# Two turns of weighted sums behind two turns of scores, with three buffers for the weights, in a five-unit attention kernel on eight cores

## The chip, the cores and the metric

The kernel runs on one Trainium2 chip, on all eight of its NeuronCores, in one launch. Each core works on one of the eight sequences of the batch with a full copy of the weights; the cores exchange nothing. A core has a matrix engine (TensorE, PE in the profile; PEld are its weight loads), VectorE (DVE), ScalarE (ACT), GpSimd (POOL) and SyncE (SP), which here only issues transfers. Each engine takes its own instructions strictly as they stand in its program, and semaphores tie the engines together. The metric is the device time in microseconds (us) of the slowest core, and lower is better. Two executions of the kernel before took 560.38 and 566.91 us; their median is 563.64 us.

## What is computed

The reference is a chain of transformer pieces on x (8 sequences of 256 rows, 128 wide) with a context of 1601 rows per sequence. A first block L0 attends over the context with one head and mixes three experts. Then come five attention units with 16 heads of 8 elements, two of them followed by a perceptron. Cut to what matters for this case:

```python
x = L0(x, cond, ctx)                       # one-head attention over ctx, three experts, a gate
# L1: unit 0 self-attention, unit 1 cross-attention over ctx, perceptron 0
# L2: unit 2 self-attention, unit 3 cross-attention over ctx (mask), perceptron 1
# L3: unit 4 cross-attention over ctx
def unit(h, src, wq, wk, wv, wo):
    q, k, v = heads(h @ wq), heads(src @ wk), heads(src @ wv)     # 16 heads of 8
    w = softmax(einsum('bhqd,bhkd->bhqk', q, k) * 8 ** -0.5)      # keys: 256, or 1601 in a cross unit
    return einsum('bhqk,bhkd->bqhd', w, v).reshape(B, T, 128) @ wo
```

Each unit is preceded by a layer norm and followed by a residual sum.

## The kernel before

`plan()` writes one list of steps, `STEPS`, and each engine walks that list and issues its own part of every step. The list therefore is the order of the work on every engine.

**Jobs.** A unit is cut in four jobs (u, s, g): s is a half of the 256 queries, g a group of four head pairs. For a job of a cross unit (1, 3, 4) the 1601 keys are 13 tiles of 128 (the last has 65), which are called turns here. The code has these steps for a job:

- `max`: TensorE multiplies one head's 128 queries with 401 keys into a bank of `ring` (L1034), VectorE takes the row maximum (L1492). 32 of these make a job: 4 pairs, 2 heads, 4 chunks of keys. `ring` has three banks, used in turn by all steps of this kind; TensorE waits until the bank of three uses ago has been read.
- `neg`: VectorE joins the 32 maxima (L1394 to L1396), TensorE transposes the result (L1049), ScalarE copies it into the stacked queries (L1281), so that the scores come out with the maximum already taken off. The scores of a job wait for its `neg`.
- `scores` of a turn: four matmuls into one of the two buffers of `st` (L1056); ScalarE then takes the exponential of all 128x1024 numbers into a buffer of `probs` (L1288).
- `values` of a turn: eight matmuls in f32 that multiply the weights in `probs` with the values, which have a column of ones, into `ob` (L1077). The trace shows two records for each of the eight, so 16 for a turn.
- `take`: ScalarE copies `ob` out (L1293).

**Order in a cross unit before.** For each turn t the planner emits the scores of turn t+1, then `slot(SHARE / 2)`, then the values of turn t, then `slot(SHARE / 2)` again. A slot does three things. It advances the chains that wait in `pending` (`chain_steps`, a count of slots for each step). It takes one step from `extras` (projections of the context for later units). And it emits maxima of the next job, as many as the credit allows; a share of 3 for a turn gives three maxima. So a turn is scores, one maximum, values, two maxima. Where no maxima can be had (their queries aren't ready), only scores and values alternate.

**Chains.** When a half's last group is done, `chain(u, s)` is pending: spread, o_turn, project, and after units 1 and 3 turn, hidden and mlp_out of the perceptron, then turn, query and stack of the next unit. Maxima of the next unit's first job can be emitted once its `stack` is done. In units 1 and 3 the chain of half 0 runs beside the jobs of half 1; that of half 1 starts after the last job.

**Buffers.** `probs` has two buffers of 128x1024; `free_probs` lets ScalarE write one when the values of two turns earlier are done. `st` has two buffers and `ring` three banks, and neither number changes.

The self-attention units (0 and 2) have two turns to a job and an order of their own.

Of the kernel before, what the change touches and what calls it, by code (L numbers as in the profile page):

```python
# [83 lines left out]
SELF_PACE = 2  # L84

WAITED_MAXIMA = 3


def plan():
# [143 lines left out]
    def ahead(n):  # L233

        u = jobs[n][0]
        while any(step[0] == "ctx_values" and step[1] == u for step, _ in extras):
            emit(extras.pop(0)[0])
# [8 lines left out]
    for n, (u, s, g) in enumerate(jobs):  # L246
        same_unit = n + 1 < len(jobs) and jobs[n + 1][0] == u
        if u in SELF_UNITS:

            if s == g == 0:  # L250
                while not all(stacked(u, h, GROUPS - 1) for h in range(HALVES)):
                    slot(0, pace=0, extra=False)
                    if ("query", u, HALVES - 1) in done:
                        while add_biases:
                            emit(add_biases.pop(0))
                negs = [self_maxima()]
                emit(negs.pop(0))
                negs.append(self_maxima())
            for t in range(TILES[u]):
                score(n, t)  # L260
            if negs:
                emit(negs.pop(0))
            if maxima and maxima[0][0][0] == u:
                negs.append(self_maxima())
            slot(0, SELF_PACE, extra=False)
            for t in range(TILES[u]):
                emit(("values", u, s, g, t))
                slot(0, SELF_PACE, extra=False)
        else:
            while ("neg", u, s, g) not in done:  # L270
                some_maxima(WAITED_MAXIMA)
                slot(0, 2 if stacked(u, s, g) else 0, extra=stacked(u, s, g))
            credit[0] = 0
            ahead(n)
            score(n, 0)
            for t in range(TILES[u]):
                if t + 1 < TILES[u]:
                    score(n, t + 1)
                elif same_unit and ("neg", *jobs[n + 1]) in done:
                    score(n + 1, 0)  # L280
                slot(SHARE / 2)
                emit(("values", u, s, g, t))
                slot(SHARE / 2)
        emit(("take", u, s, g))
        if g == GROUPS - 1:
            pending.append([[k, step] for k, step in chain(u, s)])
# [105 lines left out]
def build(nc, A, out):  # L392
    with ExitStack() as ctx:
# [33 lines left out]
        chunk_max = sb("chunk_max", [128, GP, 2, CHUNKS])  # L427
        neg_max = sb("neg_max", [128, GP, 2])
        neg_cols = sb("neg_cols", [128, 128], BF16)
        probs = sb("probs", [128, 2, TURN])  # L430
        o_sums = sb("o_sums", [128, GROUPS, T])
        den_inv, o_rows, o_norm = sb("den_inv", [128, H]), sb("o_rows", [128, D]), sb("o_norm", [128, QH])
        hT = sb("hT", [128, 2 * E + 1, T])
# [331 lines left out]
        def _(pe):  # L765
# [137 lines left out]
            def proto_sums(step):  # L903
                c = step[1]
                scores = ("proto_scores", c)
                turn_is_read(pe, scores)
                turn_is_read(pe, last_of("proto_values"))
                if c == 0:
                    pe.wait_ge(ob_cleared, 1)
                for t in range(4 * c, min(4 * c + 4, CT)):  # L910
                    r = rows_in(t)
                    p = probs[0:r, PROBS_AT[scores] % 2, (t - 4 * c) * T:(t - 4 * c + 1) * T]
                    if t == min(4 * c + 4, CT) - 1:

                        pe.wait_ge(weights_summed, c + 1)
                    if t == CT - 1:
                        pe.wait_ge(weights_summed, PROTO_TURNS + 1)
                        for n in range(2):
                            pe.matmul(ob[:, T:2 * T], ones[:], weight_sums[:, n * T:(n + 1) * T], start=False,
                                      stop=(n == 1), skip_group_check=True)  # L920
                    ins = pe.matmul(ob[:, 0:T], v0[0:r, t, :], p, start=(t == 0), stop=(t == CT - 1),  # L921
                                    skip_group_check=True)
                ins.then_inc(values_done, 1)
# [136 lines left out]
            def values(step):  # L1060
# [12 lines left out]
                for par in range(2):  # L1073
                    for j in range(GP):
                        at = (2 * j + par) * QH

                        ins = pe.matmul(ob[32 * j:32 * j + VW, half(par)],  # L1077
                                        vx[VALUES_OF[u]][0:r, t, 2 * (GP * g + j) + par, :],
                                        probs[0:r, PROBS_AT[made] % 2, at:at + QH], start=(t == 0 and par == 0),
                                        stop=(t == TILES[u] - 1), skip_group_check=True)  # L1080
                ins.then_inc(values_done, 1)

# [54 lines left out]
        def _(act):  # L1137
# [52 lines left out]

            def free_probs(step):
                n = PROBS_AT[step]
                if n >= 2:
                    act.wait_ge(values_done, n - 1)
                return probs[:, n % 2, :]

            def proto_scores(step):
                c = step[1]
# [120 lines left out]
        def _(dve):  # L1319
# [90 lines left out]
            def proto_sums(step):  # L1410
                c = step[1]
                turn_is_read(dve, ("proto_scores", c))
                r, n = (128, TURN) if c < PROTO_TURNS - 1 else (LAST, (CT - 4 * c) * T)
                p, sums = probs[0:r, PROBS_AT[("proto_scores", c)] % 2, 0:n], weight_sums[0:r, 0:n]
                if c == 0:
                    dve.tensor_copy(sums, p).then_inc(weights_summed, 1)
                else:
# [205 lines left out]
```

## Time and profile before

| | us |
|---|---|
| two executions | 560.38 and 566.91, median 563.64 |
| span of the profiled execution (slowest core, number 4) | 557.7 |
| spans of the eight cores in it | 546.7 to 557.7 |
| TensorE busy | 444.0 (80%) |
| VectorE busy | 321.8 (58%) |
| ScalarE busy | 306.7 (55%) |
| GpSimd busy | 87.4 (16%) |

The span runs from the first to the last instruction of the core; the lower of the two times is 2.7 us above it and the median 5.9 us. A busy share is a mean over stages that differ. By the order of the steps and the times of the exponentials, the jobs of unit 1 lie at 171 to 273 us, those of unit 3 at 362 to 460 and those of unit 4 at 462 to 551.

### The profile page before, as it was taken

How to read it: one execution, taken by the hardware profiler on the slowest of the kernel's cores; microseconds unless marked ns; L12 is line 12 of the kernel's file. 1: busy time of each engine (PE TensorE's matmuls, PEld its weight loads, DVE VectorE, ACT ScalarE, POOL GpSimd, SP SyncE). 2: the span in 40 equal slices, each digit the busy share in tenths (PEclk: the TensorE clock that was granted, in tenths of full speed). 3: DMA queues.
4: the chain of work that ended last, by engine and by line, in shares of the span. 5: the costliest groups of instructions: out<-in, count | busy, mean ns of one | idle time of the engine just before them, and what ended most of it. 6: DMA issues, size and time to landing. Idle time of an engine off the chain costs nothing.

```text
span 557.7 us, 12291 instructions; the slowest of 8 cores (546.7 to 557.7 us)
## 1 busy us (share of the span) xinstructions
PE 444.0 (80%) x4866; PEld 288.5 (52%) x4866; DVE 321.8 (58%) x825; ACT 306.7 (55%) x428; POOL 87.4 (16%) x143
## 2 busy tenths in 40 slices
PE   0899796677678888788747768798897889888986
PEld 0557675545434545555435446455564556555554
DVE  4273356653486868631135438678885587668810
ACT  0331335555225666668525554566568766866585
POOL 5634006630000042220000000600002002200000
PEclk9999877968678999979856689899999999999999
DMA  7950000455100004450000000055500000000000
GB/s 196 321 173 0 1 0 1 122 61 71 17 0 2 2 1 121 74 109 26 1 2 0 2 1 1 10 128 68 65 2 3 1 1 2 1 2 2 7 2 6
DMA packets 7783, 22.41 MB, mean 40 GB/s; under 512 B 926, under 2 KB 3551, under 8 KB 7154
## 3 DMA queue, kind: packets, MB, share of 16 engines
q1 hardware_dynamic: 7728, 21.62, 17.8%
q8 instruction: 41, 0.67, 0.5%
q14 instruction: 14, 0.11, 0.1%
HBM read 17.79 MB, written 3.82 MB: 39 GB/s over the span
## 4 chain that ended last, share of the span: by engine, by line
PE 57%; DVE 12%; ACT 10%; DMA 10%; issue 6%; POOL 4%; SPq 1%; ACTq 0%
PE ob L1077 14%; PE ring L1034 12%; PE st L1056 11%; DMA k_stack<-k_scratch 6%; DVE chunk_max L1492 5%; PE st L782 5%; ACT probs L1288 3%; DMA ctx_rows<-in_ctx 2%; PE st L808 2%; PE ring L782 2%; PE st L816 1%; ACT q_stack L1281 1%; PE ob L921 1%; PE st L799 1%; PE ring L844 1%
## 5 line engine op out<-in xcount | busy, mean ns | idle before, releaser
L1492 DVE TENSOR_REDUCE chunk_max<-ring 128x1 f32<-128x401 f32 (+1 forms) x384 | 197.5, 567 | 60.9 <-PE ring L1034 55.3
L1288 ACT ACTIVATE probs<-st 128x1024 f32<-128x1024 f32 (+1 forms) x172 | 174.3, 1023 | 69.1 <-PE st L1056 67.8
L1034 PE MATMUL ring<-k_stack,q_stack 128*128 128x401 bf16 (+1 forms) x384 | 111.8, 345 | 14.3 <-DMA k_stack<-k_scratch 5.4
L1077 PE MATMUL ob<-probs,v_ones 128*16 128x128 f32 (+1 forms) x2752 | 112.9, 284 | 9.3 <-ACT probs L1288 4.4
L1056 PE MATMUL st<-q_stack,k_stack 128*128 128x256 bf16 (+1 forms) x624 | 94.9, 276 | 3.0 <-ACT q_stack L1281 1.1
L1077 PEld LDWEIGHTS ob<-probs,v_ones 128*16 128x16 f32 (+1 forms) x2752 | 62.6, 98 | 51.9 <-issue 32.3
L1056 PEld LDWEIGHTS st<-q_stack,k_stack 128*128 128x128 bf16 (+1 forms) x624 | 58.4, 99 | 29.4 <-issue 9.8
L1034 PEld LDWEIGHTS ring<-k_stack,q_stack 128*128 128x128 bf16 x384 | 29.7, 98 | 51.3 <-issue 39.4
L746 POOL TENSOR_TENSOR kf<-kf,k_parts 128x401 f32<-128x401 f32 (+1 forms) x12 | 11.4, 951 | 228.5 <-ACT k_parts L1146 228.5
L1281 ACT ACTIVATE q_stack<-ring 8x512 bf16<-8x512 bf16 x40 | 23.5, 588 | 25.1 <-PE ring L1049 24.7
L782 PE MATMUL st<-parts,const_bits 128*128 128x128 bf16 x336 | 29.6, 259 | 5.6 <-DVE parts L1519 3.4
L1498 DVE TENSOR_REDUCE chunk_max<-ring 128x2 f32<-128x512 f32 x32 | 20.4, 686 | 20.9 <-PE ring L1043 20.8
L1524 DVE RECIPROCAL den_inv<-ring 128x16 f32<-128x16 f32 x10 | 2.6, 256 | 50.1 <-PE ring L1089 50.0
L782 PEld LDWEIGHTS st<-parts,const_bits 128*128 128x128 bf16 x336 | 26.5, 119 | 9.3 <-issue 4.5
L1264 ACT ACTIVATE q_stack<-st 64x512 bf16<-64x512 f32 x32 | 18.9, 590 | 18.6 <-PE st L782 18.4
L760 POOL TENSOR_SCALAR root<-rstd,root 128x1 f32<-128x1 f32 x18 | 6.1, 340 | 137.7 <-DVE rstd L1341 136.5
L1049 PE MATMUL ring<-const_bits,neg_cols 128*128 128x128 bf16 x20 | 4.8, 242 | 24.0 <-DVE neg_cols L1396 24.0
L1043 PE MATMUL ring<-self_stack,q_stack 128*128 128x256 bf16 x64 | 13.0, 339 | 8.7 <-ACT q_stack L1281 7.9
L799 PE MATMUL st<-const,ctx_rows 128*128 128x128 f32 (+1 forms) x39 | 7.5, 367 | 14.4 <-DMA ctx_rows<-in_ctx 14.4
L1517 DVE TENSOR_TENSOR whole<-whole,parts 128x128 f32<-128x128 f32 x14 | 4.3, 304 | 24.2 <-ACT parts L1244 24.2
L1049 PEld LDWEIGHTS ring<-const_bits,neg_cols 128*128 128x128 bf16 x20 | 2.0, 98 | 29.8 <-DVE neg_cols L1396 29.8
L1293 ACT ACTIVATE o_sums<-ob 128x256 f32<-128x256 f32 x20 | 7.6, 381 | 16.5 <-PE ob L1077 16.4
(189 smaller groups left out, 518.8 us busy)
## 6 DMA issues: line engine op xcount, KB each, us to landing
k_stack<-k_scratch SPq DMA_DIRECT2D x36, 200.1 KB
k_scratch<-k_parts SPq DMA_DIRECT2D x3, 1200.8 KB, 5.3
main_weights<-in_weights_main SPq DMA_DIRECT2D x1, 2304.0 KB, 22.0
const_bits<-in_const_bits SPq DMA_DIRECT2D x1, 1536.0 KB, 26.5
k_stack<-in_weights_proto SPq DMA_DIRECT2D x1, 1408.0 KB, 17.5
k_stack<-in_weights_sequence SPq DMA_DIRECT2D x1, 1284.5 KB, 13.4
k_stack<-in_fixed_rows SPq DMA_DIRECT2D x6, 200.2 KB
ctx_rows<-in_ctx SPq DMA_DIRECT2D x1, 768.0 KB
```

The source lines that it names most:

```text
L746: link(pool.tensor_tensor(kf[:, at], kf[:, at], k_parts[:, 0, at], ALU.subtract))
L782: ins = pe.matmul(dst, lhs, rhs, start=(n == 0), stop=(n == len(pairs) - 1), skip_group_check=True)
L799: ins = pe.transpose(buf[:, at:at + r], ctx_rows[0:r, t, :], ident[0:r, 0:r])
L1034: pe.matmul(free_bank(step)[:, 0:n], q_stack[:, pair, par, half(s)], stack(u)[:, pair, c * MXW:c * MXW + n], start=True, stop=True).then_i ...
L1043: ins = pe.matmul(buf[:, par * T:(par + 1) * T], q_stack[:, pair, par, half(s)], stack(u)[:, pair, 0:T], start=True, stop=True, skip_group ...
L1056: ins = pe.matmul(buf[0:r, j * 2 * QH:(j + 1) * 2 * QH], stack(u)[:, GP * g + j, t * 128:t * 128 + r], q_stack[:, GP * g + j, :, half(s)], ...
L1077: ins = pe.matmul(ob[32 * j:32 * j + VW, half(par)], vx[VALUES_OF[u]][0:r, t, 2 * (GP * g + j) + par, :], probs[0:r, PROBS_AT[made] % 2, a ...
L1264: ins = act.activation(q_stack[at, pairs, par, half(s)], buf[at], ACT.Copy)
L1281: ins = act.activation(q_stack[at, GP * g:GP * (g + 1), par, half(s)], buf[at, 0:QH].unsqueeze(1).to_broadcast([MAXROWS, GP, QH]), ACT.Copy)
L1288: act.activation(p[0:r, :], buf[0:r, :], ACT.Exp, scale=SCALE8).then_inc(st_read, 1)
L1492: dve.tensor_reduce(chunk_max[:, j, par, c:c + 1], buf[:, 0:min(MXW, NC - c * MXW)], AX.X, ALU.max).then_inc(ring_read["dve"], 1)
L1498: dve.tensor_reduce(chunk_max[:, j, :, 0], buf.rearrange("p (s n) -> p s n", s=2), AX.X, ALU.max).then_inc(ring_read["dve"], 1)
```

## The change

In cross units the loop takes two turns at a time. For both, in order, the scores of the next turn and one slot of the whole share stand first; then come the values of both turns. With 13 turns to a job the last one stands alone. `probs` gets a third buffer, since the exponentials of two further turns are written before the values of a turn free its buffer.

```diff
+TOGETHER, PROBS = 2, 3
...
             score(n, 0)
-            for t in range(TILES[u]):
-                if t + 1 < TILES[u]:
-                    score(n, t + 1)
-                elif same_unit and ("neg", *jobs[n + 1]) in done:
-                    score(n + 1, 0)
-                slot(SHARE / 2)
-                emit(("values", u, s, g, t))
-                slot(SHARE / 2)
+            for t in range(0, TILES[u], TOGETHER):
+                both = range(t, min(t + TOGETHER, TILES[u]))
+                for k in both:
+                    if k + 1 < TILES[u]:
+                        score(n, k + 1)
+                    elif same_unit and ("neg", *jobs[n + 1]) in done:
+                        score(n + 1, 0)
+                    slot(SHARE)
+                for k in both:
+                    emit(("values", u, s, g, k))
...
-        probs = sb("probs", [128, 2, TURN])
+        probs = sb("probs", [128, PROBS, TURN])
...
             def free_probs(step):
                 n = PROBS_AT[step]
-                if n >= 2:
-                    act.wait_ge(values_done, n - 1)
-                return probs[:, n % 2, :]
+                if n >= PROBS:
+                    act.wait_ge(values_done, n - PROBS + 1)
+                return probs[:, n % PROBS, :]
```

The other places take the buffer `PROBS_AT[...] % PROBS` in place of `% 2`. The change adds no instruction and takes none away; it moves them, and lines of the changed kernel stand five further down (L1034 is L1039, L1056 is L1061, L1077 is L1082).

On TensorE, in the first job of unit 3's half 0 with the maxima of the next job, two turns stand so before (`ring` are maxima, `st` scores, `ob` values):

```order
L1034 MATMUL ring<-k_stack,q_stack 128x401 x2
L1056 MATMUL st<-q_stack,k_stack 128x256 x4
L1034 MATMUL ring<-k_stack,q_stack 128x398
L1077 MATMUL ob<-probs,v_ones 16x128 x8
L1034 MATMUL ring<-k_stack,q_stack 128x398
L1034 MATMUL ring<-k_stack,q_stack 128x401
L1056 MATMUL st<-q_stack,k_stack 128x256 x4
L1034 MATMUL ring<-k_stack,q_stack 128x401
L1077 MATMUL ob<-probs,v_ones 16x128 x8
```

And two turns of the changed kernel on the same engine, from one pair of values to the next:

```order
L1082 MATMUL ob<-probs,v_ones 16x128 x16
L1061 MATMUL st<-q_stack,k_stack 128x256 x4
L1039 MATMUL ring<-k_stack,q_stack 128x401 x3
L1061 MATMUL st<-q_stack,k_stack 128x256 x4
L1039 MATMUL ring<-k_stack,q_stack 128x401 x2
L1039 MATMUL ring<-k_stack,q_stack 128x398
L1082 MATMUL ob<-probs,v_ones 16x128 x16
```

The values and one block of scores now follow one another with no maximum between them, and the six maxima stand in two runs of three.

The second place is TensorE between the last job of unit 3 and the first of unit 4. Before, the last turns of unit 3's last job (`ob` and `st`), with maxima of unit 4 (`ring`) among them, and then at once the scores of unit 4's first job:

```order
L1077 MATMUL ob<-probs,v_ones 16x128 x8
L1034 MATMUL ring<-k_stack,q_stack 128x401 x3
L1077 MATMUL ob<-probs,v_ones 16x128 x8
L1034 MATMUL ring<-k_stack,q_stack 128x398 x2
L1056 MATMUL st<-q_stack,k_stack 128x256 x8
L1089 MATMUL ring<-const,o_sums 128x4x9 x4
L1077 MATMUL ob<-probs,v_ones 16x128 x8
```

The changed kernel there, from the last scores of unit 3 (65 keys) through `stack` (L787), spread, o_turn and project (L1094, L1101, L1108), and on in the same way:

```order
L1061 MATMUL st<-q_stack,k_stack 65x256 x4
L1082 MATMUL ob<-probs,v_ones 16x128 x16
L787 MATMUL st<-parts,const_bits 128x128 x12
L1039 MATMUL ring<-k_stack,q_stack 128x401 x3
L1082 MATMUL ob<-probs,v_ones 16x128 x8
L1039 MATMUL ring<-k_stack,q_stack 128x401 x3
L787 MATMUL st<-parts,const_bits 128x128 x12
L1094 MATMUL ring<-const,o_sums 128x4x9 x4
L1039 MATMUL ring<-k_stack,q_stack 128x398 x2
L1039 MATMUL ring<-k_stack,q_stack 128x401
L1101 MATMUL ring<-const,o_rows 128x128
L1039 MATMUL ring<-k_stack,q_stack 128x401 x3
```

All 32 maxima of unit 4's first job now stand behind the last scores of unit 3, with the whole chain of half 1 as far as mlp_out among them, and the scores of unit 4 begin behind those.

## Rows read from the trace of the kernel before

**Rows 1.** Cores: span and mean granted TensorE clock
```profile
core 4: 557.7 us, clock 0.900
```

**Rows 2.** Windows: stretch us, length, busy us of each engine (instructions), granted clock
```profile
150.00:171.00 21.00, 15.02 (x76) 7.68 (x74) 17.09 (x40) 6.22 (x12) 0.00 (x0) 0.81 0.00 1
...
435.60:460.40 24.80, 21.88 (x318) 13.36 (x318) 18.66 (x39) 17.12 (x21) 0.00 (x0) 1.00 0.01 1
...
445.00:455.00 10.00, 10.00 (x154) 5.84 (x146) 9.54 (x20) 6.46 (x7) 0.00 (x0) 1.00 0.01 2
```

**Rows 3.** Timeline, TensorE, a turn with maxima: start us, length us, what
```profile
204.82 0.63 PE L1077 MATMUL ob<-probs,v_ones 128*16 128x128 f32 x16
205.39 0.52 PE L1034 MATMUL ring<-k_stack,q_stack 128*128 128x401 bf16 x2
205.74 0.60 PE L1056 MATMUL st<-q_stack,k_stack 128*128 128x256 bf16 x4
206.18 0.33 PE L1034 MATMUL ring<-k_stack,q_stack 128*128 128x401 bf16 x1
206.44 0.63 PE L1077 MATMUL ob<-probs,v_ones 128*16 128x128 f32 x16
```

**Rows 4.** The first of those value blocks without its first four records
```profile
204.94 0.51 PE L1077 MATMUL ob<-probs,v_ones 128*16 128x128 f32 x12
```

**Rows 5.** Timeline, VectorE, maxima without a wait between them
```profile
158.35 2.97 DVE L1492 TENSOR_REDUCE chunk_max<-ring 128x1 f32<-128x398 f32 x6
```

**Rows 6.** Timeline, 165.7 to 166.1 us: TensorE held by a bank
```profile
165.21 1.05 DVE L1492 TENSOR_REDUCE chunk_max<-ring 128x1 f32<-128x401 f32 x2
...
165.92 0.33 PE L1034 MATMUL ring<-k_stack,q_stack 128*128 128x398 bf16 x1 [0.15 <-DVE chunk_max L1492]
```

**Rows 7.** Timeline: a maximum's matmul and the VectorE instruction that waited for it
```profile
168.52 0.33 PE L1034 MATMUL ring<-k_stack,q_stack 128*128 128x401 bf16 x1
...
168.89 0.57 DVE L1492 TENSOR_REDUCE chunk_max<-ring 128x1 f32<-128x401 f32 x1 [0.52 <-PE ring L1034]
```

**Rows 8.** Line L1492, all maxima of cross units: VectorE idle before them, us, times
```profile
  PE ring L1034: 55.3, 51
```

**Rows 9.** Timeline, ScalarE, turns without maxima (two exponentials to a row)
```profile
541.05 2.13 ACT L1288 ACTIVATE probs<-st 128x1024 f32<-128x1024 f32 x2 [0.16 <-PE st L1056]
543.34 2.13 ACT L1288 ACTIVATE probs<-st 128x1024 f32<-128x1024 f32 x2 [0.16 <-PE st L1056]
```

**Rows 10.** Timeline: the weight loads of values in the same turns
```profile
542.13 0.35 PEld L1077 LDWEIGHTS ob<-probs,v_ones 128*16 128x16 f32 x16 [0.29 <-ACT probs L1288]
```

**Rows 11.** Timeline, ScalarE, a `neg` among turns, then the end of unit 3
```profile
456.02 1.02 ACT L1288 ACTIVATE probs<-st 128x1024 f32<-128x1024 f32 x1 [0.59 <-PE st L1056]
...
459.38 1.02 ACT L1288 ACTIVATE probs<-st 65x1024 f32<-65x1024 f32 x1 [0.25 <-PE st L1056]
...
462.49 1.02 ACT L1288 ACTIVATE probs<-st 128x1024 f32<-128x1024 f32 x1 [0.68 <-PE st L1056]
```

**Rows 12.** Timeline: a `neg` with no turns beside it, to the first exponential
```profile
167.73 0.18 DVE L1394 TENSOR_REDUCE neg_max<-chunk_max 128x8 f32<-128x32 f32 x1
...
171.00 1.94 ACT L1288 ACTIVATE probs<-st 128x1024 f32<-128x1024 f32 x2 [1.13 <-PE st L1056]
```

**Rows 13.** Timeline, VectorE: spread, and project with the norm's start
```profile
463.74 0.26 DVE L1524 RECIPROCAL den_inv<-ring 128x16 f32<-128x16 f32 x1 [0.77 <-PE ring L1089]
464.03 0.29 DVE L1525 TENSOR_TENSOR o_rows<-ring,den_inv 128x128 f32<-128x128 f32 x1
...
466.95 0.29 DVE L1535 TENSOR_TENSOR x<-x,ring 128x128 f32<-128x128 f32 x1 [0.71 <-PE ring L1103]
...
468.26 0.15 DVE L1341 TENSOR_SCALAR rstd<-root 128x1 int32<-128x1 int32 x1
```

**Rows 14.** Timeline, ScalarE: hidden of perceptron 1, half 1
```profile
473.97 1.28 ACT L1302 ACT_TABLE_LOAD   x1
...
475.26 1.14 ACT L1302 ACTIVATE hT<-st,columns 128x128 f32<-128x128 f32 x4
```

More of the change, by code:

```diff
@@ L911, in proto_sums @@
                     r = rows_in(t)
-                    p = probs[0:r, PROBS_AT[scores] % 2, (t - 4 * c) * T:(t - 4 * c + 1) * T]
+                    p = probs[0:r, PROBS_AT[scores] % PROBS, (t - 4 * c) * T:(t - 4 * c + 1) * T]
                     if t == min(4 * c + 4, CT) - 1:
@@ L1078, in values @@
                                         vx[VALUES_OF[u]][0:r, t, 2 * (GP * g + j) + par, :],
-                                        probs[0:r, PROBS_AT[made] % 2, at:at + QH], start=(t == 0 and par == 0),
+                                        probs[0:r, PROBS_AT[made] % PROBS, at:at + QH], start=(t == 0 and par == 0),
                                         stop=(t == TILES[u] - 1), skip_group_check=True)
@@ L1413, in proto_sums @@
                 r, n = (128, TURN) if c < PROTO_TURNS - 1 else (LAST, (CT - 4 * c) * T)
-                p, sums = probs[0:r, PROBS_AT[("proto_scores", c)] % 2, 0:n], weight_sums[0:r, 0:n]
+                p, sums = probs[0:r, PROBS_AT[("proto_scores", c)] % PROBS, 0:n], weight_sums[0:r, 0:n]
                 if c == 0:
```

## The prediction

> **What bounds the kernel now.** I read the spans of the cores first (all comparisons below are for core 4, the slowest [rows 1]), then the windows, to see which engine has no room in which stage, and then the timeline of single turns, since the change does nothing but move work inside turns.
>
> The cross units have two kinds of turns. In the first the maxima of the next job run along. There a turn takes 1.61 us on TensorE, from one block of values at 204.82 to the next at 206.44 [rows 3]: the values block and the way out of it 0.57, two maxima 0.35, scores 0.44, one maximum and the way into the values 0.26. TensorE is busy 10.00 of 10 us in such a stretch [rows 2]. VectorE is close behind. Six maxima back to back span 2.97 us, each record being 0.56, so one follows the other after (2.97 - 0.56) / 5 = 0.48 us [rows 5], and three need 1.45 of the 1.61 us. ScalarE has 0.59 us free per turn [rows 11]. So TensorE sets the pace with a margin of only 10% over VectorE.
>
> In the second kind no maxima are left. Two turns take 543.34 - 541.05 = 2.29 us [rows 9], and the weight load of the values waits for the exponential [rows 10]: a loop through exponential, values, next scores and the exponential after them.
>
> **The change in turns without maxima.** Now scores, scores, values, values. The second block of values needs the exponential of its own turn; the next scores of that buffer's successor stand right behind it, and their exponential closes the same loop: exponential 1.02, values with the way out 0.57, scores 0.44 and the hand-over, 2.29 us for two turns as before. The saved switches end in a longer wait ahead of the second values. I take 0, with 0.28 per pair as the most it can give (two turns on TensorE alone: 2 x (0.57 + 0.44) = 2.02 and no wait).
>
> **The change in turns with maxima.** First TensorE alone. Inside a values block the quarters follow every 0.11 us (204.94 plus 0.51 less 0.28 puts the last at 205.17, two steps on [rows 4]), and the way out from there is 0.22. Two blocks in a row thus take 0.12 + 7 x 0.11 + 0.12 = 1.01 instead of 1.13, and one way in (0.26 against the 0.17 of a plain maximum) drops out. A pair would cost 3.22 - 0.20 = 3.02 us, and VectorE needs 6 x 0.48 = 2.9. That is the gain that can be had.
>
> But the order now holds, between the sixth maximum of one pair and the first of the next, the way in 0.26, two blocks of values 1.01 and scores 0.44: 1.71 us in which TensorE makes no maximum [rows 3, 4]. VectorE can bridge that only with what lies ready in the three banks of `ring`. Two latencies decide. A maximum that waits for TensorE starts 0.37 us after its matmul does [rows 7]. A matmul that waits for a bank starts 0.71 us after the VectorE instruction that reads this bank does (165.21 to 165.92) [rows 6]. Set the start of the sixth matmul to 0. It had to wait for the third maximum's bank, so VectorE began that one at -0.71 at the latest, and the sixth at -0.71 + 3 x 0.48 = 0.74; it is free for another at 1.22. The next pair's first matmul comes at 1.71 and its maximum at 2.08. VectorE is idle for 0.86 us in every pair. The backlog can't be larger, since three banks hold no more. TensorE then runs through matmuls two and three and the scores, and is held at the fourth until 2.08 + 0.71 = 2.79, the fifth until 3.27, the sixth until 3.76. So a pair takes 3.76 us against 3.22, 0.54 more. ScalarE is no bound: two exponentials of 1.02 fit, and the third buffer lets them run ahead.
>
> A rule of the Trainium skill speaks for the smaller number. Perfetto Trace Analysis, section Identifying Performance Opportunities, says that independent groups of matmuls should rotate through different PSUM banks, so that ScalarE or VectorE empties one while the next group runs. By this rule alone the rotation hides the maxima and a pair would cost 3.02 us, which is the first rival below. The rows go the other way only because the burst without maxima is longer than the banks can bridge; no row shows such a burst yet.
>
> How many pairs: each of the units 1, 3 and 4 has 4 x 32 maxima, those of its first job now stand alone, and 96 at six to a pair make 16 pairs. 48 x 0.54 = **+26 us**. A lone thirteenth turn costs about the same per turn. Some of it comes back: a `neg` among turns costs 3.36 - 1.61 = 1.75 us [rows 11], because TensorE waits while VectorE runs dry and restarts. Nine are left among pairs, where VectorE runs dry anyway. At best each saves the 0.86, together 8; at worst nothing. I take **-2**.
>
> **The step between units 3 and 4.** A turn now has one slot in place of two, so the chain of half 0 comes half as fast, and `stack` of unit 4 comes only with the last turns of unit 3. Before, the 32 maxima of unit 4's first job ran beside unit 3's last job, and 462.49 - 460.40 = 2.1 us after the end of its last exponential (459.38 + 1.02) unit 4's first exponential began [rows 11]. Now they stand alone:
> - VectorE works through 32 x 0.48 = 15.5 us. Among them stand spread (0.26 + 0.29) and twice the residual with the start of a norm, 466.95 to 468.41, 1.46 each [rows 13]: 3.5. Then `neg` and its way to the first exponential, 171.00 - 167.73 = 3.3 [rows 12]. Together 22.3, or 20.2 more than the 2.1.
> - Unit 3's last job took 24.80 us [rows 2] and loses its maxima: 13 turns at 1.14 are 14.9, and with mlp_out, turn, query and the two stacks of unit 4 I take 17.0. That is -7.8.
> - Unit 4's first job is rid of the chain as far as mlp_out. Its `hidden` alone holds ScalarE for two table loads of 1.28 and 1.14 [rows 14]. I take -3.0; VectorE covers that now with the maxima.
>
> Together **+9.4 us**, between +5 (stacks hidden, chain quite free) and +14 (TensorE held by the chain while VectorE runs dry). Other moves of chains and projections cost nothing: the keys of unit 3 come some three turns later, but unit 3 needs them over 100 us on. The third buffer adds no instruction.
>
> **Sum.** 26 - 2 + 9.4 = +33.4 us on a span of 557.7, so 591 us. The median of the executions is 5.9 above that span, and on its level it is 563.6 + 33.4 = **597 us**, 5.9% slower.
>
> **The rivals.**
> - *The banks do bridge the burst* (TensorE's own pace of 3.02): 48 x -0.20 = -9.6 with +9.4 is 563 us, no change. For it speaks that VectorE was never the bound and was idle 55.3 us before maxima [rows 8]; against it that three banks are 1.45 us and the burst with the latency 2.08.
> - *Faster*: the saved switches count in every pair, also without maxima. 48 x 0.20 and 27 pairs x 0.28 are 17, less the lower bound of 5 at the step between units: 552 us, the edge of a visible gain. It decides from the point where VectorE loses under 0.05 us in a pair, and its idle time there would have to vanish.
> - *Half the starving*: if a bank comes back much sooner than the 0.71 us, say 0.4, a pair costs 0.23 more: +11 and with the step 20, less 2: 582 at most, down to 572.
> - *The clock falls.* Stretches with maxima ran at a granted clock of 1.00, full 2.4 GHz, with TensorE busy all the time; in the stretch where maxima stood alone it was 0.81, partly 1.2 GHz [rows 2]. TensorE now pauses 0.75 us in every pair. Were a third of the 48 pairs at the lower level, their 3.02 us of work would become up to 6.0: 16 x 2.3 = +37, so 634 us.
>
> The clock's rival has a page behind it: TensorE: Matmul & The Clock Gate, section A second HAM failure mode, tells of a kernel whose short pauses between groups of matmuls, as it went round the PSUM banks, let the clock swing between its two levels. By that rule the last rival would hold; the stretch at 0.81 agrees that it can happen.
>
> **Chances.** Starving banks with the step between units 0.70; half the starving 0.09; banks bridge 0.10; faster 0.03; clock 0.08. The likeliest gives 597. Its own range is 584 to 611: the latencies could make a pair 0.40 to 0.65 dearer (19 to 31), the `neg` give 8 to 0, the step cost 5 to 14. With half the starving the range goes down to 580, and a few pairs at the lower clock put it up to 612. Two per cent, 11 us, is about what a measurement of this kernel can tell from no change. Slower by more holds for the first, for most of the half and for the clock: 0.86; within it 0.11; faster 0.03.
>
> **What would show it.** In the profile of the changed kernel: exponentials of a pair with maxima 3.7 to 3.8 us apart from those of the next (3.0 if the banks bridge); VectorE's idle time before maxima up from 55.3 by about 48 x 0.8 = 38 us, in gaps of 0.8 or so; TensorE idle at the fourth to sixth maximum, released by VectorE; pairs without maxima at 2.29; some 22 us between the last exponential of unit 3 and the first of unit 4. The prediction is wrong if VectorE has no gap behind the values, or if the gap between the units is under 15 us.

## The result, and the profile after

The changed kernel took 604.18 us, median of 2 runs (600.95 to 607.41), against 563.64 us before. The ratio is 1.080, 95% interval 1.070 to 1.091: slower by 8%, forecast was 5.9%, 597 us. The ratios and intervals here and below compare only undisturbed executions (no die over 1% longer than the other at a lower granted clock, none over 1.5% above its kernel's fastest), and so aren't the quotients of the medians beside them (604.18 / 563.64 is 1.072). The profiled execution has a span of 605.6 us on its slowest core, core 2; core 4, on which the prediction was worked out, took 589.6 us against 557.7 [rows 1].

The spans of these two cores of the changed kernel, with the mean granted clock:

```profile
core 2: 605.6 us, clock 0.873
...
core 4: 589.6 us, clock 0.878
```

VectorE's waits ahead of the maxima of the changed kernel, on core 4, as [rows 8] for before; below, the line's group on the page of core 2 (busy us, mean ns | idle before it us, what ended most of it), and below that the group of the matmuls they wait for:

```profile
  PE ring L1039: 81.6, 70
```
```profile
L1497 DVE TENSOR_REDUCE chunk_max<-ring 128x1 f32<-128x401 f32 (+1 forms) x384 | 193.3, 567 | 93.3 <-PE ring L1039 92.8
L1039 PE MATMUL ring<-k_stack,q_stack 128*128 128x401 bf16 (+1 forms) x384 | 115.9, 366 | 32.4 <-DVE chunk_max L1497 10.7
```

One maximum costs what it cost before (mean 0.567 us); VectorE waits 26 us longer for them on core 4 and nearly 38 us longer on the slowest core. That TensorE in turn waits for VectorE can be seen only in part there (10.7 us), since a matmul's record is 0.33 us long and one that is held until 0.48 us after its predecessor leaves only 0.15 us of idle time. It is plain in a pair of turns.

Timeline of the changed kernel, core 4, job 1 of unit 3, TensorE and VectorE: one pair of turns from its first scores to the next pair's (rows with other engines or instructions are left out at the dots):

```profile
396.36 0.61 PE L1061 MATMUL st<-q_stack,k_stack 128*128 128x256 bf16 x4
...
396.81 0.68 PE L1039 MATMUL ring<-k_stack,q_stack 128*128 128x398 bf16 x3
...
397.18 2.98 DVE L1497 TENSOR_REDUCE chunk_max<-ring 128x1 f32<-128x398 f32 x6 [0.78 <-PE ring L1039]
397.32 0.60 PE L1061 MATMUL st<-q_stack,k_stack 128*128 128x256 bf16 x4
397.90 0.33 PE L1039 MATMUL ring<-k_stack,q_stack 128*128 128x401 bf16 x1
398.38 0.33 PE L1039 MATMUL ring<-k_stack,q_stack 128*128 128x401 bf16 x1
398.86 0.33 PE L1039 MATMUL ring<-k_stack,q_stack 128*128 128x401 bf16 x1 [0.15 <-DMA k_stack<-k_scratch]
399.12 1.07 PE L1082 MATMUL ob<-probs,v_ones 128*16 128x128 f32 x32
400.12 0.61 PE L1061 MATMUL st<-q_stack,k_stack 128*128 128x256 bf16 x4
...
400.94 1.53 DVE L1497 TENSOR_REDUCE chunk_max<-ring 128x1 f32<-128x401 f32 x3 [0.78 <-PE ring L1039]
```

VectorE runs six maxima without a break, then waits 0.78 us. The period is 400.94 - 397.18 = 3.76 us. TensorE makes the first three matmuls of maxima at once, the next three 0.48 us apart, which is VectorE's step [rows 5]. The row that puts one of them down to a DMA names a releaser that doesn't set this beat: on core 2 the same wait of 0.15 us, at 378.51 and at 379.00 us, is put down to VectorE's maxima. Then comes the stretch without any maximum from 399.12, two blocks of values and scores, until the matmuls that follow 400.12.

ScalarE's timeline of the changed kernel, core 4: two pairs with maxima, and two without any:

```profile
397.01 1.97 ACT L1293 ACTIVATE probs<-st 128x1024 f32<-128x1024 f32 x2 [1.67 <-PE st L1061]
400.76 1.97 ACT L1293 ACTIVATE probs<-st 128x1024 f32<-128x1024 f32 x2 [1.78 <-PE st L1061]
...
450.00 1.94 ACT L1293 ACTIVATE probs<-st 128x1024 f32<-128x1024 f32 x2 [0.93 <-PE st L1061]
452.29 1.94 ACT L1293 ACTIVATE probs<-st 128x1024 f32<-128x1024 f32 x2 [0.35 <-PE st L1061]
```

With maxima 3.75 us (3.22 before, [rows 3]), without 2.29, as before [rows 9]. At the end of unit 3, in the same view:

```profile
458.28 3.06 ACT L1293 ACTIVATE probs<-st 128x1024 f32<-128x1024 f32 x3
...
488.77 1.94 ACT L1293 ACTIVATE probs<-st 128x1024 f32<-128x1024 f32 x2
```

488.77 - (458.28 + 3.06) = 27.4 us without an exponential, where before there were 2.1 [rows 11].

Where the time went, by stage. From ScalarE's timeline of each core I took the time from a job's first exponential to that of the next job. Medians over the 8 cores in us (where jobs are taken together, the sum of their medians); the last two kernels are experiments told below:

```
stage                         before  after  spread  two slots
unit 1, jobs 1 to 4 together   102.0  107.7   101.1      107.6
unit 3, job 1                   23.8   29.8    24.9       26.7
unit 3, job 2                   23.0   26.1    31.7       26.1
unit 3, job 3                   26.4   28.0    24.9       28.3
unit 3, job 4 (to its end)      24.8   15.6    17.2       27.1
between units 3 and 4            2.1   27.4    27.5        4.1
unit 4, jobs 1 to 3             73.7   79.3    73.8       78.9
unit 4, job 4                   15.1   14.6    14.6       14.6
```

### The profile page after: what moved, and what is told of

Its sections match the earlier page's. It is cut to its first block, busy times and chain, and to the rows that moved or that the text cites. A ratio compares the mean times of both kernels' runs of the same rounds, so it can differ in the third digit from the quotient of the medians.

```text
span 605.6 us, 12290 instructions; the slowest of 8 cores (589.6 to 605.6 us)
## 1 busy us (share of the span) xinstructions
PE 466.8 (77%) x4866; PEld 303.2 (50%) x4866; DVE 317.7 (52%) x825; ACT 302.9 (50%) x428; POOL 87.4 (14%) x143
## 4 chain that ended last, share of the span: by engine, by line
PE 44%; DVE 17%; DMA 15%; ACT 11%; issue 8%; POOL 3%; SPq 1%; ACTq 0%
DMA k_stack<-k_scratch 11%; DVE chunk_max L1497 11%; PE ob L1082 11%; PE st L1061 9%; PE ring L1039 6%; PE st L787 4%; ACT probs L1293 3%; DMA k_scratch<-k_parts 2%; DMA ctx_rows<-in_ctx 2%; PE ring L787 2%; PE st L813 2%; POOL kf L751 1%; POOL k_parts L753 1%; PE ring L1094 1%; SPq L674 1%
## 5 line engine op out<-in xcount | busy, mean ns | idle before, releaser
L1497 DVE TENSOR_REDUCE chunk_max<-ring 128x1 f32<-128x401 f32 (+1 forms) x384 | 193.3, 567 | 93.3 <-PE ring L1039 92.8
L1293 ACT ACTIVATE probs<-st 128x1024 f32<-128x1024 f32 (+1 forms) x172 | 170.6, 1023 | 105.8 <-PE st L1061 104.3
L1039 PE MATMUL ring<-k_stack,q_stack 128*128 128x401 bf16 (+1 forms) x384 | 115.9, 366 | 32.4 <-DVE chunk_max L1497 10.7
L1082 PE MATMUL ob<-probs,v_ones 128*16 128x128 f32 (+1 forms) x2752 | 105.3, 290 | 16.5 <-issue 9.8
L1061 PE MATMUL st<-q_stack,k_stack 128*128 128x256 bf16 (+1 forms) x624 | 99.5, 291 | 6.0 <-ACT q_stack L1286 2.0
L1082 PEld LDWEIGHTS ob<-probs,v_ones 128*16 128x16 f32 (+1 forms) x2752 | 69.3, 101 | 45.3 <-issue 23.5
L1039 PEld LDWEIGHTS ring<-k_stack,q_stack 128*128 128x128 bf16 x384 | 39.2, 104 | 84.1 <-issue 61.2
L1061 PEld LDWEIGHTS st<-q_stack,k_stack 128*128 128x128 bf16 (+1 forms) x624 | 56.7, 104 | 39.8 <-issue 24.8
L787 PE MATMUL st<-parts,const_bits 128*128 128x128 bf16 x336 | 29.6, 259 | 6.8 <-DVE parts L1524 4.0
L787 PEld LDWEIGHTS st<-parts,const_bits 128*128 128x128 bf16 x336 | 26.6, 119 | 10.5 <-issue 5.5
L1269 ACT ACTIVATE q_stack<-st 64x512 bf16<-64x512 f32 x32 | 18.9, 591 | 22.0 <-PE st L787 21.7
L1540 DVE TENSOR_TENSOR x<-x,ring 128x128 f32<-128x128 f32 x12 | 3.5, 288 | 47.4 <-PE ring L787 38.5
L1054 PE MATMUL ring<-const_bits,neg_cols 128*128 128x128 bf16 x20 | 4.8, 242 | 26.6 <-DVE neg_cols L1401 26.5
L1048 PE MATMUL ring<-self_stack,q_stack 128*128 128x256 bf16 x64 | 11.2, 296 | 9.0 <-ACT q_stack L1286 8.2
```

What stands on the lines that cost most here:

```text
L787: ins = pe.matmul(dst, lhs, rhs, start=(n == 0), stop=(n == len(pairs) - 1), skip_group_check=True)
L1039: pe.matmul(free_bank(step)[:, 0:n], q_stack[:, pair, par, half(s)], stack(u)[:, pair, c * MXW:c * MXW + n], start=True, stop=True).then_i ...
L1048: ins = pe.matmul(buf[:, par * T:(par + 1) * T], q_stack[:, pair, par, half(s)], stack(u)[:, pair, 0:T], start=True, stop=True, skip_group ...
L1061: ins = pe.matmul(buf[0:r, j * 2 * QH:(j + 1) * 2 * QH], stack(u)[:, GP * g + j, t * 128:t * 128 + r], q_stack[:, GP * g + j, :, half(s)], ...
L1082: ins = pe.matmul(ob[32 * j:32 * j + VW, half(par)], vx[VALUES_OF[u]][0:r, t, 2 * (GP * g + j) + par, :], probs[0:r, PROBS_AT[made] % PROB ...
L1269: ins = act.activation(q_stack[at, pairs, par, half(s)], buf[at], ACT.Copy)
```

## The experiments

**Undo the burst alone: two maxima behind the scores, one behind each block of values.** The pairs stay, both scores ahead of both values, but one maximum now stands between the two blocks of values; the chain keeps its slower pace. In the changed kernel, with `slot` leaving out the chain's steps where pace is None:

```diff
-                    slot(SHARE)
+                    slot(SHARE - 1)
                 for k in both:
                     emit(("values", u, s, g, k))
+                    slot(1, pace=None, extra=False)
```

> The changed kernel with the same maxima, chains and extras per pair of turns, but the six maxima of a pair placed two behind each scores and one behind each values, so that the values of two turns are no longer one block. Starving banks (my theory): the longest stretch of TensorE without a maximum falls from 1.71 to 0.8 us, VectorE is never dry, and a pair takes TensorE's own 3.2 us in place of 3.76; the gap between the last exponential of unit 3 and the first of unit 4 stays 27 us; time 604 - 20 = about 583. Rival (the pairs are slow because of the clock, of ScalarE's order or of the chains at half pace): a pair stays at 3.7 to 3.8 and the time at 600 to 608.

584.22 us, ratio to before 1.037 (1.029 to 1.046). VectorE's timeline, core 4:

```profile
409.19 3.11 DVE L1499 TENSOR_REDUCE chunk_max<-ring 128x1 f32<-128x401 f32 x6 [0.26 <-PE ring L1041]
412.56 2.18 DVE L1499 TENSOR_REDUCE chunk_max<-ring 128x1 f32<-128x401 f32 x4 [0.26 <-PE ring L1041]
```

The wait fell from 0.78 to 0.26 us and the pair from 3.76 to 3.37. The last 0.15 us above 3.22 are a bank once more, as TensorE's timeline of this pair shows:

```profile
409.43 0.50 PE L1041 MATMUL ring<-k_stack,q_stack 128*128 128x398 bf16 x2
...
410.20 0.65 PE L1041 MATMUL ring<-k_stack,q_stack 128*128 128x401 bf16 x2
```

Four maxima now stand in a row with only scores between them, and there are three banks. The fourth began at 410.52, 0.72 us after VectorE had started (at 409.80) on the maximum whose bank it takes, the 0.71 of [rows 6]; so these two matmuls take 0.65 us where two that aren't held take 0.50. The burst behind the maxima is shown as a cause, worth 1.080 - 1.037 = 4.3%, or 20 us by the medians. The stretch between units 3 and 4 stayed at 27.5 us, so that one has a cause of its own.

**Make the banks fewer.** If three banks are what limits the bridge, two must make it shorter by one step of VectorE:

```diff
-RING_BANKS = 3
+RING_BANKS = 2
```

> The changed kernel with two banks in ring in place of three. Starving banks: the same arithmetic with two banks (0.37 us from matmul to maximum, 0.71 from the start of a maximum to the next matmul in its bank, 0.48 between maxima) gives 4.48 us for a pair in place of 3.76, and 0.54 in place of 0.48 us per maximum where maxima stand alone; 48 x 0.72 + 96 x 0.06 = +40, so about 644. Rival (the banks are not what holds it): a pair stays within 0.1 of 3.76, and the time rises by under 12.

666.84 us, 1.188 (1.178 to 1.199). VectorE's timeline, core 4:

```profile
407.05 3.35 DVE L1497 TENSOR_REDUCE chunk_max<-ring 128x1 f32<-128x401 f32 x6 [1.14 <-PE ring L1039]
411.54 3.36 DVE L1497 TENSOR_REDUCE chunk_max<-ring 128x1 f32<-128x401 f32 x6 [1.14 <-PE ring L1039]
```

The pair is 411.54 - 407.05 = 4.49 us, as the count of banks and latencies gave it (4.48). The time of the whole kernel was missed by 23 us: projections, self units and the maxima that stand alone use `ring` too and pay as well. Between units 3 and 4 it was 34.5 us instead of 27.4, and by the medians over the cores unit 1 began 5.6 us later and 9.2 more lay between units 1 and 3.

**Undo the slower chain alone.** The pair stays as in the change, but each slot is cut in two halves, so that the chain gets as many turns to move as before:

```diff
-                    slot(SHARE)
+                    slot(SHARE / 2)
+                    slot(SHARE / 2)
```

> The changed kernel with two half slots behind each scores in place of one whole slot: chains and extras run at the pace of before, the maxima still stand in two runs of three. The first job of unit 4 gets its maxima beside the last job of unit 3 again. Theory (the half pace of the chains is a cost by itself, 15 us): the gap between units 3 and 4 falls from 27 to about 2 us, unit 3's last job grows from 15.6 to some 27 us, pairs with maxima stay at 3.76; time about 590. Rival (the gap only moves the same work, since the maxima must be taken somewhere): within 4 us of 604.

587.9 us, 1.045 (1.035 to 1.054). ScalarE's timeline, core 4, last exponential of unit 3 and first ones of unit 4:

```profile
472.32 1.02 ACT L1294 ACTIVATE probs<-st 65x1024 f32<-65x1024 f32 x1
...
477.44 3.06 ACT L1294 ACTIVATE probs<-st 128x1024 f32<-128x1024 f32 x3
```

477.44 - 473.34 = 4.1 us, and the pairs are still at 3.76. The step between the units is shown as the second cause, worth 3.6%, 16 us by the medians. Not all of that is the step: unit 3's last job and the gap together fell from 43.0 to 31.2 us, by 11.8, and 3.1 fell in unit 3's first job, where a stall told below went away on some cores.

**Slower chain in the kernel before.** The same cause from the other side: turns as before, but only the first of the two slots of a turn moves the chain.

```diff
                 emit(("values", u, s, g, t))
-                slot(SHARE / 2)
+                slot(SHARE / 2, pace=None, extra=False)
```

> The kernel before with its own order of scores, maxima and values and two buffers of weights, but chains and extras advanced once in a turn and not twice, as the change does. This is the second part of the change alone. Theory: turns with maxima stay at 1.61 us, the gap between the last exponential of unit 3 and the first of unit 4 grows from 2 to about 27 us, unit 3's last job falls by 9; time 563.6 + 15 = about 578. Rival (the gap is filled only because VectorE is starved in the pairs): under 568.

589.5 us, 1.056 (1.043 to 1.069). The turns kept their 1.61 us, 27.2 us opened between units 3 and 4, and the last job of unit 3 fell to 18.1. The size has to be read from the stages, since the granted clock was 0.83 to 0.86 in 20 of the 32 readings of a core in this run and 0.89 or more in those it is compared with: gap and last job together cost 25.1 - 6.7 = 18.4 us where 15 was expected. This part of the loss needs neither pairs nor a third buffer.

**Maxima ahead of the pair.** One maximum stands behind the values, ahead of the next scores, which cuts the stretch without maxima by the scores.

```diff
+                slot(1, pace=None, extra=False)
                 for k in both:
...
-                    slot(SHARE)
+                    slot(2 if k == t else 3)
```

> The changed kernel with the pair of values kept together, but one maximum placed ahead of the first scores, two ahead of the second and three ahead of the values: the stretch without a maximum is only the two blocks of values, 1.27 us. The arithmetic of the starving banks gives 3.44 us for a pair (before 3.22, changed 3.76); time about 592. If TensorE's saved switches (0.20 a pair) could be had as soon as the burst is this short, a pair would take 3.02 to 3.1 and the time would be under 575. If the length of the burst doesn't matter: 3.76 and 604.

582.97 us, 1.033 (1.024 to 1.042). VectorE's timeline, core 4:

```profile
406.99 3.11 DVE L1499 TENSOR_REDUCE chunk_max<-ring 128x1 f32<-128x401 f32 x6 [2.09 <-PE ring L1041]
410.44 3.11 DVE L1499 TENSOR_REDUCE chunk_max<-ring 128x1 f32<-128x398 f32 x6 [0.34 <-PE ring L1041]
```

A pair takes 3.45 us (3.44 expected). With the values still beside one another, a shorter stretch without maxima gives a shorter pair by the arithmetic of the banks. The time was 9 us lower than expected, and why stays open.

**Both causes undone**, with both scores still ahead of both values and three buffers:

```diff
-                    slot(SHARE)
+                    slot(1)
+                    slot(1)
                 for k in both:
                     emit(("values", u, s, g, k))
+                    slot(1, pace=None, extra=False)
```

> The changed kernel with both repairs: maxima spread over the pair (two behind each scores, one behind each values) and chains and extras advanced twice in a turn. The values of a pair are still behind both scores, and the weights still have three buffers. If starving banks and slow chains are the whole loss, the time is that of before plus what a spread pair still costs over two turns of before, 3.37 - 3.22 = 0.15, over 64 pairs: 563.6 + 10 = about 573, with 2 to 5 us between units 3 and 4. If a third cause is left, 580 or more.

570.7 us, 1.018 (1.012 to 1.024). Of the 8.0% the two causes together take 6.3, and apart 4.3 and 3.6: they add up to 7.9, as near as the intervals allow. Each of these shares also holds what the edit did to the stall told below; of the 6.3% it is some 3 us, since unit 3's first job has no stall here on any core. The gap between units 3 and 4 is back at 2.0 us. What is left, 1.8%, goes with pairs that are still 3.37 us and not 3.22.

**The third buffer alone**, with the order of before, so that ScalarE may run one exponential further ahead (`PROBS = 3`, used as in the change).

> The kernel before with three buffers for the weights and nothing else. ScalarE never waited for a buffer of weights, so both theories say 563.6 within 3 us, turns at 1.61 and 1.14 us. A change here would mean that the place of the buffers in memory, or ScalarE's freedom, counts by itself.

569.09 us, 1.014 (0.995 to 1.032): by the time no change is shown, and every stage of units 1, 3 and 4 has the length of before to 0.3 us. By the stages it neither costs nor gives.

**Use the buffer otherwise: scores two turns ahead, no pairs.** `AHEAD` is 2. The thought was to keep maxima spread out and yet break the loop that the turns without maxima run through.

```diff
-            score(n, 0)
+            for k in range(AHEAD):
+                score(n, k)
...
-                if t + 1 < TILES[u]:
-                    score(n, t + 1)
+                score_ahead(t + AHEAD)
                 slot(SHARE / 2)
                 emit(("values", u, s, g, t))
                 slot(SHARE / 2)
```

> Three buffers for the weights used another way: single turns as before, but the scores of two turns ahead in place of one stand ahead of the values. Chains, extras and maxima at the pace of before. The loop exponential, values, scores that held turns without maxima to 2.29 us for two is opened, since scores no longer stand behind values that wait for the exponential before; two such turns should take TensorE's own 2.02 us, over some 54 turns 7 us, and turns with maxima stay at 1.61: about 557. Rival (that loop isn't what holds them): 2.29 stays, and the time is 563.

576.81 us, 1.030 (1.020 to 1.041), slower where a little gain was expected. Part of it is the clock, granted at 0.85 to 0.87 in 16 of 40 readings of a core; the stages of the table sum to some 7 us more than before. TensorE's timeline, core 4, turns without maxima:

```profile
444.68 0.63 PE L1084 MATMUL ob<-probs,v_ones 128*16 128x128 f32 x16
445.24 0.61 PE L1063 MATMUL st<-q_stack,k_stack 128*128 128x256 bf16 x4
445.78 0.63 PE L1084 MATMUL ob<-probs,v_ones 128*16 128x128 f32 x16
446.34 0.61 PE L1063 MATMUL st<-q_stack,k_stack 128*128 128x256 bf16 x4
446.88 0.63 PE L1084 MATMUL ob<-probs,v_ones 128*16 128x128 f32 x16
```

The loop is broken: TensorE has no gap. But a turn with its two switches is 446.88 - 445.78 = 1.10 us, 2.20 for two against 2.29, so 0.09 is all there is to win. Against it stand the 5.4 us that open between units 3 and 4, and a stall that fell into job 2 of unit 3, 31.0 us instead of 23.0.

**That stall.** TensorE stood still with no releaser in several kernels, at one or two places in its stream, the same on all cores that had it. Core 2 of the changed kernel, TensorE in job 1 of unit 3, then the DMA view of the same stretch (queue: packets, MB, share of 16 engines); below, spread on core 4:

```profile
387.87 1.06 PE L1082 MATMUL ob<-probs,v_ones 128*16 128x128 f32 x16 [4.22 <-issue]
```
```profile
q1 hardware_dynamic: 91, 0.25, 51.3%
q8 instruction: 1, 0.02, 3.0%
```
```profile
393.08 0.50 PE L1041 MATMUL ring<-k_stack,q_stack 128*128 128x401 bf16 x1 [4.76 <-issue]
```

In these 4 us the DMA engines are half busy with the loads of `k_stack`, and among them stands one packet of instructions: 3.0% of 16 engines over 4 us are 1.92 us. Over the whole span such a packet takes 0.005 x 16 x 605.6 / 41 = 1.2 us by this row of the page:

```profile
q8 instruction: 41, 0.67, 0.5%
```

So the suspicion was that TensorE waits for its next instructions, which queue behind the key loads. To test it the loads of unit 4's keys, which run here, were cut to an eighth or less in the changed kernel and in the one with scores two ahead (unit 4 then works on old keys and its output is wrong).

```diff
-                        sp.dma_start(stack(u)[p:p + HD, :, 0:NC], src).then_inc(k_loaded, 16)
+                        n_ = 8 if u == 4 else NC
+                        sp.dma_start(stack(u)[p:p + HD, :, 0:n_], src[:, :, 0:n_]).then_inc(k_loaded, 16)
```

> The changed kernel with the twelve loads that fill the stacked keys of unit 4 cut from 1601 to 8 columns each; unit 4 then works on old keys, its output is not the reference's, and every instruction on the engines stays. TensorE stood still for 3.7 to 6.4 us at the same instruction (the 5563rd of its records) on four of the eight cores of the changed kernel, in the first job of unit 3 while these loads ran, with no semaphore to wait for. Theory (it waits for its next block of instructions, whose transfer comes late among the loads): the stall at that instruction is gone on all cores, the first job of unit 3 takes 26.7 us on all of them, and the time falls by 3 to 6, to about 599. Rival (a wait of the engine that has nothing to do with transfers): stalls and 604 stay.

> The kernel with the scores of two turns ahead and three buffers, with the same loads for unit 4 cut to 8 columns (its output is not the reference's either). It stood still at the 6075th and 6331st record of TensorE (they are 256 apart, as 5563 is from 5819 and 6075), and its second job of unit 3 took 31.0 us against 23.0 before. Theory (late instructions): 23 us for that job, no such stall, time about 569. Rival (looking two turns ahead is slow by itself there): 27 us or more stay.

602.71 us, 1.067 (1.059 to 1.075), and with scores two ahead 566.2, 1.008 (1.000 to 1.016). Job 1 of unit 3 is now 26.7 us on all 8 cores (26.7 to 34.5 with the full loads), and in the other kernel job 2 is 22.9 on seven cores and 24.0 on one (27 to 35 with them). The time of the first shows no gain by itself: the fall by 3 to 6 us that was expected is within the intervals of 1.067 and 1.080. TensorE's waits with no releaser ahead of values (us in all, times, longest), core 2 of the changed kernel with and without those loads:

```profile
PE ob L1082 <- issue: 9.8, 3, 4.2
```
```profile
PE ob L1083 <- issue: 4.5, 3, 2.5
```

The stall of 4.22 us is gone. That the loads bring it is shown. That it is the fetch of instructions is argued, from the packet beside it and from the distance: over all kernels the stalls of unit 3 stand at the 5563rd, 6075th and 6331st record of TensorE (matmuls and weight loads together), 512 and 256 apart. The kernel before has none over 2.5 us there on any core, the changed one has it on four of 8; why not on the others, at the same record, isn't known.

The stall costs more than its own length, since the clock falls in it. The window behind it on core 2 (length, busy us of PE, PEld, DVE, ACT, POOL, then the granted clock, the share of DMA and GB/s):

```profile
387.00:391.00 4.00, 3.13 (x25) 1.82 (x25) 0.74 (x2) 1.02 (x1) 0.00 (x0) 0.50 0.53 68
```

The granted clock is 0.50, the level of 1.2 GHz, after TensorE had stood still for 4.22 us, and a value block takes 1.06 us there where it takes 0.63 at 1.00. So the job grew by 32.9 - 26.7 = 6.2 us for a stall of 4.22.

## Why the prediction was right, and where it missed

**Pairs with maxima: right.** 3.76 us was forecast from a step of 0.48, a bank that is back 0.71 us after VectorE starts on it and a matmul that is answered after 0.37; 3.76 was measured, and 4.49 with two banks. VectorE's wait of 0.78 is the 0.86 of the working, less the 0.08 by which a maximum's record of 0.56 us is longer than the step of 0.48. The rule weighed there (the Trainium skill, Perfetto Trace Analysis, section Optimizing Tensor Performance, where it stands: rotate groups of matmuls through PSUM banks so that another engine can empty one meanwhile) holds only as long as the ready banks last: here three last 3 x 0.48 = 1.45 us, the burst with its latency 2.08.

**How many pairs: a little too many.** 48 x 0.54 gave 26, less 2 for `neg`. On core 4 the nine jobs with maxima besides unit 3's last grew from 22.7, 27.6, 35.1, 23.7, 23.0, 26.4, 25.4, 25.6 and 22.7 us to 25.1, 30.3, 32.6, 26.6, 26.1, 28.1, 27.4, 27.7 and 24.2, together by 15.9. Unit 1's last job, which has no maxima, grew by 3.0 as the one ahead of it fell by 2.5: work moved between the two. That is +19 where 24 stood. The prediction took all 48 pairs to starve; on core 4 VectorE has only 25 waits of 0.78 or 0.79 us, none to five in a job. The rest meet a `neg` or a step of the chain, at which both kernels wait. So VectorE's idle time ahead of maxima grew by 26 us there and not by the 38 that were forecast, the part between units 3 and 4 included.

**Turns without maxima: right,** 2.29 before and after.

**The step between units 3 and 4: the mechanism right, the size too small.** +9.4 was forecast with a bound of +14. Measured on core 4: the gap +25.3 (2.1 to 27.4), unit 3's last job -9.3 (24.8 to 15.5), together +16.0, outside the bound. Two terms were mis-sized. The first is the 22.3 us of the gap. VectorE's timeline, core 4, its first maxima for unit 4 and what stands at their end:

```profile
463.60 2.98 DVE L1497 TENSOR_REDUCE chunk_max<-ring 128x1 f32<-128x401 f32 x6 [4.28 <-PE ring L1039]
...
476.68 1.53 DVE L1497 TENSOR_REDUCE chunk_max<-ring 128x1 f32<-128x401 f32 x3 [0.20 <-PE ring L1039]
479.50 2.98 DVE L1497 TENSOR_REDUCE chunk_max<-ring 128x1 f32<-128x401 f32 x6 [1.29 <-PE ring L1039]
...
485.28 0.19 DVE L1399 TENSOR_REDUCE neg_max<-chunk_max 128x8 f32<-128x32 f32 x1
```

The sum took VectorE to start with the last exponential and never to wait. It started 2.3 us later (463.60 against 461.34), since the queries of unit 4 came only then, as ScalarE's timeline shows:

```profile
461.94 1.20 ACT L1269 ACTIVATE q_stack<-st 64x512 bf16<-64x512 f32 x2 [0.59 <-PE st L787]
```

Within the 21.7 us to the `neg_max` it waited 0.61 + 0.20 + 1.29 + 0.35 = 2.45 us for TensorE, which had the chain beside the maxima; from there to the exponential it was 3.49 and not 3.3. These make the 5.1 to within 0.1. The second term is the -3.0 for unit 4's first job, freed of the chain: it went from 25.4 to 27.4, grown like every other job with maxima, so the relief can't be seen. The chain had been covered there before.

**What was not foreseen.** The prediction said of other moves of chains and projections that they cost nothing. Unit 3's first job had a median of 29.8 us over the cores where core 4 shows 26.6: that is the stall, with the lower clock behind it, 6 to 8 us on four cores, among them core 2, the slowest, and nothing on the other four. Core 4, without it, grew by 31.9 us, against 33.4 forecast: 19 for the pairs, 16 for the step, 1.0 around unit 2 and less 4.1 ahead of unit 1's first exponential (171.0 to 166.9), in a stretch that the change doesn't touch. That the sum comes so near is in part luck: the pairs were taken 5 too dear and the step 7 too cheap, and without the 4.1 it would be 36. From the slowest core before to the slowest after it is 605.6 - 557.7 = 47.9.

**The clock: this rival fell** for the pairs. The windows of core 4 (length, busy us of PE, PEld, DVE, ACT, POOL, then the granted clock, the share of DMA and GB/s), first a stretch of pairs with maxima, then the gap between units 3 and 4:

```profile
394.00:409.10 15.10, 12.20 (x165) 7.12 (x166) 11.91 (x26) 7.65 (x9) 0.00 (x0) 1.00 0.53 62
...
461.30:488.80 27.50, 18.75 (x108) 9.97 (x106) 19.97 (x52) 8.44 (x17) 6.12 (x16) 0.83 0.00 1
```

In these pairs the granted clock stays at 1.00, the level of 2.4 GHz, with TensorE busy for 12.20 of 15.10 us and pausing in every pair. The Trainium skill (TensorE: Matmul & The Clock Gate, section A second HAM failure mode) warns of a swing between the levels with such pauses; here it didn't come. In the gap the mean is 0.83, so part of that stretch ran at 1.2 GHz, as where maxima stood alone before [rows 2]. How much of the 27.4 us is the clock's wasn't measured.

*Banks bridge* and *faster* fell with the 3.76 and with the kernel that has both causes undone, still 1.8% above before. *Half the starving* fell with a bank's return as it was taken.

## What to carry to other kernels

Before matmuls of one consumer are put side by side, count the longest stretch in which the producer feeds the other engine nothing, add the latency of a restart, and set it against banks times that engine's step: an engine that is 90% busy doesn't make up for a hole. A reordered loop also changes how often everything else that hangs on its slots gets a turn; price that work's last due time first, as it cost as much here as the edit's own effect. And a switch that costs 0.1 us is won only where TensorE is the bound; where a loop through ScalarE sets the pace it is worth nothing.

## What the runs showed of the hardware that was not expected

TensorE stopped for 2.6 to 6.4 us (shorter stops aren't counted here) with no semaphore in sight while key loads kept the DMA engines half busy: 4.22 us on a core of the changed kernel, 4.76 with the maxima spread, at the same records of its stream on the cores that had it, and no longer once the loads were cut. Behind the stall of 4.22 us the granted clock was 0.50 over 4 us. Four cores of the changed kernel ran the same loads and the same stream without a stall. A few us of a comparison between two orders can thus come from where the stream stands when a large load runs.
